# The last 512 rows of a sandwich layer in two halves, with their phases in turn, on eight cores

### Which function is being tuned?

```python
def attn(x):                                  # 16 heads of 64, S = 4096, D = 1024
    x = layernorm(x) * ln_gamma + ln_beta
    q, k, v = heads(x @ Wq), heads(x @ Wk), heads(x @ Wv)
    w = softmax(q @ k.T / 8)
    return merge(w @ v) @ Wo
def ffn(x):
    xp = shift_down_by_one_row(x)
    xr, xk = mu_r * x + (1 - mu_r) * xp, mu_k * x + (1 - mu_k) * xp
    return sigmoid(xr @ W_r.T) * (square(relu(xk @ W_k.T)) @ W_v.T)
x = x + layernorm(attn(layernorm(x)))
x = x + layernorm(ffn(layernorm(x)))
```

### What was edited?

Chunk 7 is cut into chunks 7 and 8 of 256 rows. The last items of attention run by query block, so that chunk 7's attention is whole before the last five items. The late groups get a new order, six banks, and a planner that goes on through the tail. In the tail the normed rows are turned by TensorE (groups x) instead of through HBM, ScalarE empties o, k and x and writes the two norms (D, E), and four weight buffers, where the pairs' keys and values of attention lay, are loaded once after the last attention batch. Queries are loaded by item in six slots.

```diff
+NC = 9
+TILE0 = [4 * c for c in range(8)] + [30]
+NTILE = [4] * 7 + [2, 2]
+MAIN_END = NB + 8
 def item_of(i):
...
+    if j >= 14 * P2:
+        return P1 + (j - 14 * P2) % P2, 14 + (j - 14 * P2) // P2
-TAIL_BANKS = 4
+TAIL_BANKS = 6
...
+    for c in range(8):
+        seq += tiles("o", c)
...
+            v = tiles("v", c - 1)
+            seq += keys(c - 1, 4, 8) + (v if c < 7 else v[:4] + turns(7) + v[4:])
+        seq += tiles("r", c) + (keys(c, 0, 4) if c < 7 else tiles("o", 8) + keys(7, 0, 8))
+    v = tiles("v", 7)
+    seq += v[:2] + turns(8) + v[2:] + keys(8, 0, 8) + tiles("r", 8) + tiles("v", 8)
...
+    for _name, _wc, _buf in (("wo", _c, _p), ("wv", _c - 1, _p), ("wr", _c, 1 - _p), ("wk", _c, _p)):
+        if _wc < 0 or (_c == 7 and _name in ("wr", "wk")):
             continue
...
+W_TAIL = ("wr", "wk", "wo", "wv")
+for _buf, _name in enumerate(W_TAIL):
+    for _wc in (7, 8):
+        W_OF.setdefault((_name, _wc), (2 + _buf, 1))
...
+ON_ACT = ("D", "E")
+RANK = {"D": 0, "ksq": 0, "Y": 1, "X": 1, "Z": 1, "os": 2, "B": 2, "C": 2, "C2": 2, "vs": 3, "E": 3}
...
+        if tail and waiting and group_may_go(waiting[0], b):
+            here = [waiting.pop(0)]
+            late[here[0][3:]] = b
...
+        if tail:
+            queue = sorted(queue + mixes, key=lambda what: RANK[what[0]])
...
-    wf_sb = [at("wf0_sb", CT * D, BF16, 131072), at("wf1_sb", CT * D, BF16, 147456)]
+    wf_sb = [at(f"wf{i}_sb", CT * D, BF16, o) for i, o in
+             enumerate((131072, 147456, 49152, 65536, 81920, 98304))]
...
+        def tail_weights(k):
+            e.wait_ge(s_sct, NU)
+            e.wait_ge(s_vs, NB)
+            for n in range(CT):
+                e.dma_start(out=wf_sb[2 + k][:, n * D:(n + 1) * D],
+                            in_=wf_hbm[W_TAIL[k]][:, n * D:(n + 1) * D]).then_inc(d_wl[2 + k], 16)
...
+            if b == NB + 3:
+                for k in range(len(W_TAIL)):
+                    tail_weights(k)
...
+            elif kind == "x":
+                n = rest[0]
+                e.wait_ge(s_mix, c)
+                e.wait_ge(s_fmm, g + 1)
+                e.activation(xnT3[:, 2 * n:2 * n + 2, 16:16 + tok(c)],
+                             bank(g).rearrange("p (c t) -> p c t", t=tok(c)), AF.Copy).then_inc(s_fea, 1)
...
+                e.activation(xn_sb[i % 2][:], T_sb[T_OF[("o", c, k)] % 4][:], AF.Identity, scale=d["rs"][1],
+                             bias=nb4_sb[:, i % 2:i % 2 + 1]).then_inc(s_xna, 1)
...
+                e.activation(t[:], t[:], AF.Identity, scale=d["rs"][2],
+                             bias=nb5_sb[:, i % 2:i % 2 + 1]).then_inc(s_n5a, 1)
...
+            if kind == "x":
+                for k in range(4):
+                    c = 2 * KIND_OF[g][2] + k // 2
+                    mm = e.matmul(bank(g)[:, k * 128:(k + 1) * 128], xn_sb[k % 2][:, c * 128:(c + 1) * 128],
+                                  ident_sb[:], start=True, stop=True)
+                mm.then_inc(s_fmm, 1)
```

More of the change, by code:

```diff
@@ L30, with tok, tile, chunk_end @@
 ATT_END = 8 * P1 * 16
+NC = 9
+TILE0 = [4 * c for c in range(8)] + [30]
+NTILE = [4] * 7 + [2, 2]
+MAIN_END = NB + 8
+def tok(c):
+    return 128 * NTILE[c]
+def tile(c, t):
+    return TILE0[c] + t
+def chunk_end(c):
+    return P1 * 16 + P2 * (TILE0[c] + NTILE[c]) // 2
 def item_of(i):
@@ L81, in make_groups, with tiles, turns, keys @@
                 pend = None
-    tiles = [(t, ec) for t in range(4) for ec in range(2)]
-    for c in range(NCH):
-        seq += [("o", c, t, ec) for t, ec in tiles]
+    def tiles(kind, c):
+        return [(kind, c, t, ec) for t in range(NTILE[c]) for ec in range(2)]
+    def turns(c):
+        return [("x", c, n) for n in range(4)]
+    def keys(c, lo, hi):
+        return [("k", c, f) for f in range(lo, hi)]
+    for c in range(8):
+        seq += tiles("o", c)
         if c == 0:
@@ L113, in make_groups @@
             flip = 1 - flip
-        if b + (6 if kind in ("o", "v", "r") else len(parts)) > NB + VLAG:
+        if late or b + (6 if kind in ("o", "v", "r") else len(parts)) > NB + VLAG:
             late = True
@@ L123, in make_groups @@
                 b += 1
-        groups.append((None if kind == "gap" else g, first, b - 1) + grp)
+        groups.append((None if kind == "gap" else g, first, None if late else b - 1) + grp)
         if kind != "gap":
@@ L138 @@
         ENDS.setdefault(_x[2], []).append(_x)
-ENDS_AT = {x[3:]: x[2] for x in GROUPS if x[1] is not None}
 LATE = [x for x in GROUPS if x[1] is None]
@@ L150 @@
 for _x in REAL:
-    _who = "a" if _x[3] == "r" or (_x[1] is None and _x[3] in ("o", "k")) else "d"
+    _acts = _x[3] in ("o", "k", "x")
+    _who = "a" if _x[3] == "r" or (_x[1] is None and _acts) else "d"
     _n[_who] += 1
@@ L168 @@
         TH_AT.setdefault(2 * _x[2] + 2, []).append(_x)
[L171 to L218, removed]
@@ L223 @@
 W_SEQ = []
-_p = 0
 _busy = [None, None]
[L226 to L229, removed]
+for _c in range(8):
+    _p = _c % 2
+    for _name, _wc, _buf in (("wo", _c, _p), ("wv", _c - 1, _p), ("wr", _c, 1 - _p), ("wk", _c, _p)):
+        if _wc < 0 or (_c == 7 and _name in ("wr", "wk")):
             continue
         W_SEQ.append((_name, _wc, _buf, _busy[_buf]))
-        _busy[_buf] = G_OF[{"wo": ("o", _wc, 3, 1), "wr": ("r", _wc, 3, 1), "wv": ("v", _wc, 3, 1),
-                            "wk": ("k", _wc, 7)}[_name]]
-    _p = 1 - _p
@@ L235 @@
-W_SEQ.append(("wv", NCH - 1, _p, _busy[_p]))
+        _end = NTILE[_wc] - 1
+        _busy[_buf] = G_OF[{"wo": ("o", _wc, _end, 1), "wr": ("r", _wc, _end, 1),
+                            "wv": ("v", _wc, _end, 1), "wk": ("k", _wc, 7)}[_name]]
 W_OF, _wn = {}, [0, 0]
@@ L276, in pieces @@
         return [("sq", grp[7], grp[0])]
-    out = []
     if kind == "k":
[L279 to L284, removed]
+        return [("ksq", grp[4], grp[5])]
+    if kind in ("o", "v"):
+        c, t, ec = grp[4:]
+        out = [("os" if kind == "o" else "vs", c, t, ec)]
+        if ec == 1:
+            out += [(stage, c, t) for stage in (("B", "C", "C2", "D") if kind == "o" else ("E",))]
+            if kind == "o" and t == NTILE[c] - 1 and c < 7:
+                out += [("X", c, k) for k in range(CT)]
+        return out
+    if kind == "r" and grp[4] < 7 and grp[5:] == (0, 0):
+        return [("Y", grp[4], k) for k in range(CT)] + [("Z", grp[4], 0)]
+    if kind == "x" and grp[5] == 3:
+        first, then = ("X", "Y") if grp[4] == 7 else ("Y", "X")
+        out = [(first, grp[4], k) for k in range(CT)] + [(then, grp[4], k) for k in range(CT)]
+        return out + [("Z", 7, 0)] if grp[4] == 7 else out
+    return []
 DELAY = {"B": (("os", 1), 2), "C": (("B", None), 0), "C2": (("C", None), 0), "D": (("C2", None), 2),
@@ L291, with at_batch @@
 FIRST = {"os": "B", "C": "D", "vs": "E"}
+TR_LAG = 3
+ON_ACT = ("D", "E")
+RANK = {"D": 0, "ksq": 0, "Y": 1, "X": 1, "Z": 1, "os": 2, "B": 2, "C": 2, "C2": 2, "vs": 3, "E": 3}
 def plan_pieces():
-    plan, mixes, queue = [], [], []
+    plan, mixes, queue, late = [], [], [], {}
+    waiting = [x for x in GROUPS if x[1] is None]
     put = {}
+    def at_batch(what):
+        return put.get(what, 4 * NB)
     def may_go(what, b):
         kind, c, k = what[0:3]
+        if kind == "X" and c < 7:
+            return (c == 0 or at_batch(("Z", c - 1, 0)) <= b) and \
+                at_batch(("D", c, NTILE[c] - 1)) + TR_LAG + tok(c) * 7 * (k + 1) // 2048 <= b
+        if kind == "Z":
+            return at_batch(("X", c, CT - 1)) <= b and at_batch(("Y", c, CT - 1)) <= b
@@ L300, in may_go @@
         if kind in DELAY:
             (before, ec), delay = DELAY[kind]
-            if put.get((before, c, k) if ec is None else (before, c, k, ec), NB * 2) + delay > b:
+            if at_batch((before, c, k) if ec is None else (before, c, k, ec)) + delay > b:
                 return False
[L304 to L308, removed]
-        room = 1.95 - (0.75, 1.1, 1.05, 1.05, 0.55, 0, 0, 0)[step]
+        i = tile(c, k) - 2
@@ new lines, in may_go, with group_may_go @@
+        return kind not in FIRST or i < 0 or any(
+            (FIRST[kind], c2, i - TILE0[c2]) in put for c2 in range(NC) if 0 <= i - TILE0[c2] < NTILE[c2])
+    def group_may_go(grp, b):
+        kind, c, *rest = grp[3:]
+        if kind == "o":
+            needs = [] if b >= MAIN_END + 3 else [("none", 0, 0)]
+        elif kind == "x":
+            needs = [("D", c, NTILE[c] - 1)] + ([("Z", 7, 0)] if c == 8 else [("Z", 6, 0)])
+        elif kind in ("r", "k"):
+            needs = [("X" if kind == "r" else "Y", c, CT - 1)]
+        else:
+            needs = [("ksq", c, CT - 1)]
+        if kind in ("o", "v") and T_OF[(kind, c, rest[0])] >= 4:
+            was, c2, t2 = T_KIND[T_OF[(kind, c, rest[0])] - 4]
+            needs.append(("D" if was == "o" else "E", c2, t2))
+        return all(at_batch(what) < b for what in needs)
@@ L310, in plan_pieces @@
+    b = 0
+    while b < MAIN_END + 1 or waiting or mixes or queue:
```

(218 more changed lines are left out.)

20 lines of the change are left out of this document (11 added, 9 removed).

### What does the profiler show before the change?

One profiled execution on the slowest core, in us unless ns is written; L12 is line 12 of the kernel. 1 busy time (PEld: TensorE's weight loads), 2 busy tenths in 40 slices (PEclk: granted clock), 3 DMA queues, 4 the chain that ended last, 5 costly groups with the idle time before them and its releaser, 6 DMA issues.

```text
span 2453.4 us, 113740 instructions; the slowest of 8 cores (2428.0 to 2453.4 us)
## 1 busy us (share of the span) xinstructions
PE 2232.7 (91%) x47370; PEld 1285.0 (52%) x47370; DVE 1303.3 (53%) x2433; ACT 2208.7 (90%) x2314; POOL 221.4 (9%) x369
## 2 busy tenths in 40 slices
PE   5999999999999999879799999899999999999847
PEld 3555555655555555435455555455555555555423
DVE  6534443444344444326437747647656656567474
ACT  5799999999999999999999999899998999999501
POOL 1211100000000010001001001001001001011021
PEclk9999999999999999999999999999999999999978
DMA  7754532201001222304124524525425325435374
GB/s 191 220 125 70 71 66 50 50 26 46 29 29 34 67 69 68 99 27 124 35 62 128 131 62 139 121 63 143 117 86 157 81 91 160 106 108 130 93 198 104
DMA packets 142992, 231.74 MB, mean 94 GB/s; under 512 B 47008, under 2 KB 79776, under 8 KB 139296
## 3 DMA queue, kind: packets, MB, share of 16 engines
q1 hardware_dynamic: 115712, 142.65, 20.4%
q0 software_dynamic: 26784, 81.82, 14.9%
HBM read 163.59 MB, written 75.50 MB: 97 GB/s over the span
## 4 chain that ended last, share of the span: by engine, by line
PE 83%; issue 5%; ACT 4%; DVE 3%; DVEq 2%; DMA 2%; SPq 0%; POOL 0%; ACTq 0%; POOLq 0%
PE ps L1159 28%; PE ps L1183 22%; PE ps L1200 21%; PE ps L1206 8%; ACT exp_sb L735 3%; PE ps L1037 1%; PE ps L1048 1%; DMA x_sb<-x 1%; PE ps L1027 1%; ACT rt_sb L721 1%; DVEq L901 0%; DVEq L884 0%; DVE st_sb L886 0%; DVEq L780 0%; DMA muk_c<-muk 0%
## 5 line engine op out<-in xcount | busy, mean ns | idle before, releaser
L735 ACT ACTIVATE exp_sb<-ps,bias_cols 128x1024 bf16<-128x1024 f32 x2048 | 2088.0, 1175 | 66.9 <-PE ps L1183 60.2
L1200 PE MATMUL ps<-exp_sb,v_sb 128*32 128x256 bf16 x16384 | 755.1, 276 | 12.9 <-issue 8.4
L1183 PE MATMUL ps<-q_sb,k_sb 64*128 64x256 bf16 x8192 | 654.4, 273 | 55.1 <-ACT exp_sb L735 41.8
L1206 PE MATMUL ps<-exp_sb,onesw 128*32 128x256 bf16 x8192 | 585.9, 274 | 15.9 <-issue 15.9
L1183 PEld LDWEIGHTS ps<-q_sb,k_sb 64*128 64x128 bf16 x8192 | 308.3, 94 | 517.2 <-issue 488.8
L1200 PEld LDWEIGHTS ps<-exp_sb,v_sb 128*32 128x32 bf16 x16384 | 345.6, 96 | 241.0 <-issue 234.8
L983 DVE COPY os_sb<-ps 128x512 f32<-128x512 f32 x128 | 88.4, 691 | 346.7 <-PE ps L1206 346.5
L993 DVE RECIPROCAL rec_sb<-rec_sb 128x128 f32<-128x128 f32 x256 | 244.0, 953 | 21.8 <-issue 0.4
L1206 PEld LDWEIGHTS ps<-exp_sb,onesw 128*32 128x32 bf16 x8192 | 223.5, 97 | 25.4 <-issue 19.4
L1159 PE MATMUL ps<-xs_sb,w2b_sb 128*32 128x512 bf16 x2560 | 174.0, 380 | 4.9 <-issue 3.6
L1159 PE MATMUL ps<-wf_sb,kact_sb 128*32 128x512 bf16 x2048 | 136.9, 387 | 31.8 <-DVE kact_sb L923 25.1
(11 more groups left out here) (101 smaller groups left out, 1611.9 us busy)
## 6 DMA issues: line engine op xcount, KB each, us to landing
out<-T_sb POOLq DMA_DIRECT2D x64, 512.0 KB, 5.4
x_sb<-x SPq DMA_DIRECT2D x32, 512.0 KB, 4.7
xs_sb<-xt_h SPq DMA_DIRECT2D x16, 1024.0 KB, 5.3
x_sb<-x POOLq DMA_DIRECT2D x32, 512.0 KB, 4.4
wf_sb<-wo_b SPq DMA_DIRECT2D x64, 256.0 KB, 5.6
wf_sb<-wr_b SPq DMA_DIRECT2D x64, 256.0 KB, 5.5
wf_sb<-wk_b SPq DMA_DIRECT2D x64, 256.0 KB, 6.5
wf_sb<-wv_b SPq DMA_DIRECT2D x64, 256.0 KB, 6.7
```

The source lines that it names most:

```text
L735: e.activation(exp_sb[:, (u % EB) * 1024:(u % EB + 1) * 1024], ps[:, (u % SC) * 1024:(u % SC + 1) * 1024], AF.Exp, bias=bias_cols[:, k:k + ...
L1183: mm = e.matmul(ps[:, o + h * 512 + kt * 256:o + h * 512 + kt * 256 + 256], k_at(p, (2 * (u % 16) + kt) * 128, 128)[64 * h:64 * h + 64, :] ...
L1200: e.matmul(ps[32 * j:32 * j + 32, 6 * 512:6 * 512 + 256], v_at(p, 2 * (u % 16) + kt, j), exp_sb[:, eo:eo + 256], start=(u % 16 == 0 and kt ...
L1206: mm = e.matmul(ps[32 * j:32 * j + 32, 6 * 512 + 256:7 * 512], onesw[:], exp_sb[:, eo:eo + 256], start=False, stop=(u % 16 == 15), tile_po ...
```

### What were the times without the change?

| | before |
|---|---|
| median of 3 runs, us | 2449.5 (2447.48 to 2597.72) |
| the profiled execution's own time, us | 2454.92 |
| its span (slowest core, 6), us | 2453.4 |
| spans of the 8 cores, us | 2428.0 to 2453.4 |
| TensorE busy | 2232.7 us (91%) |
| ScalarE busy | 2208.7 us (90%), of it 2088.0 us exponentials |
| VectorE busy | 1303.3 us (53%) |
| last exponential ends, us from the start | 2303 |

### What was predicted before the run?

ScalarE and TensorE were taken to hold the kernel until the last exponential, then TensorE's late groups and waits and VectorE's pace. Terms 17 - 26 - 8 = -17 us, perhaps 2 back, gave 2434 us, range 2412 to 2455.

### Did it help?

Run time went up by 1.9%.

| | before | after |
|---|---|---|
| median of 3 runs, us | 2449.5 | 2497.44 |
| ratio to the runs of before | | 1.019, 95% interval 1.0145 to 1.0236 |
| span of the profiled execution, us | 2453.4 (core 6) | 2495.8 (core 1) |
| start of the last exponential, mean over the 8 cores | 2288.0 | 2304.2 |
| tail: mean span of the cores less that start | 152.4 | 180.2 |

The cores' mean spans (2440.4 and 2484.4 us) differ by 44.0 us: 16.2 us were lost before the last exponential, 27.8 us behind it.

The account below looks back on a forecast made before the run.

Parts of the forecast that it names:

- The stretch up to the last exponential stays within a few microseconds: Up to 2303 us: ScalarE and TensorE hold the kernel, filler order stays to chunk 6, so only a few microseconds' change.
- The output weights stand behind four whole weights, 11 us on the path: Tail: 20 us of issue ahead on SyncE's queue move chunk 7's o from 2322 to about 2333 us.
- Of 34 us of waits for VectorE I keep 8: Tail: most of TensorE's waits for squared keys (18.1 us) and mixed rows (15.7 us) go; 8 us stay.
- 6 us of added groups: Tail: 42 full groups, 16 half-width key groups and 8 turns make 92 us of TensorE work, 6 more.
- VectorE's two norms: Tail, value phases and end: VectorE loses two norms, worth about 8 us.
- residual rows delayed behind the 8 MB: Tail, slower case: the burst delays these rows and VectorE's fixed order makes TensorE wait in every phase; about 2465 us.

### Why was the prediction wrong?

The forecast was 2434 us, a gain of some 15 us; measured were 2497.44 us against 2449.5. The main cause is where the change puts bulk weight loads among the transfers of SyncE's queue, in two places: 2 MB of gate weights just ahead of each chunk's transposed loads, and 8 MB, the four weight buffers loaded once after the last attention batch, ahead of the first late output weights. With that queue alone put in another order (the transposed loads ahead of the gate weights as before; the late groups' weights all from those four buffers, in the order of need, which also spares two loads) the same change took 2436.54 us, 0.9941 of the kernel before (0.9926 to 0.9956). The new order of the groups and of VectorE's pieces did not slow the kernel there.

**"The stretch up to the last exponential stays within a few microseconds": this step failed.** The list of filler groups there is indeed the same, but the change put the transposed loads behind the 2 MB of gate weights on SyncE's queue, so that these weights are issued 4.5 us before a chunk's last store of normed rows and no longer 14 us behind it. The store, on GpSimd's queue, then took 6.8 us to land and not 2.4 (2.5 with the loads moved back), and the transposed loads, which wait for it, started that much later; and VectorE's new order wants them 7.8 us behind the store, where the old one wanted them 13.4 us behind it. VectorE works in a fixed order and waited for them 16.4 us in the mean over cores, so the copy that empties the attention bank came late, and TensorE's wait for that copy rose from 3.5 to 21.0 us. The last exponential started 16.2 us later. With the loads moved back and nothing else, it started 24.5 us earlier than in the change, and the kernel took 2469.11 and 2472.38 us. The prediction put no price on either in this stretch: the kernel before shows no wait of VectorE for these loads, but a wait of zero tells nothing of how much room there is.

**"The output weights stand behind four whole weights, 11 us on the path": right mechanism, mis-sized term.** The mean wait for them went from 8.1 to 27.9 us, so 20 us and not 11. I had counted 20 us of issue for the 8 MB and then the time that a lone weight takes; measured on the slowest cores were 22.0 us for the issues ahead, 8.0 us in place of 5.0 to issue the weight itself, and 9.0 us in place of 7.1 until its last piece landed. And I had not counted the second load of the same kind: the value weights of chunk 6, which go into the same buffer, are issued only after the output groups are done, behind the last attention load; TensorE waited another 7.3 us for them. Putting the 8 MB behind the first load showed the link: the first wait fell to 6.0 us and the second rose to 24.9, with the tail only 4.7 us shorter. Serving all late groups from the four buffers, which spares 4 MB, took 34 us off the tail (179.1 to 144.9 us with VectorE's old order, 179.2 to 144.2 with the new one).

The Trainium skill's page "DMA: Bandwidth & Descriptors", section "Queues, rings and completion order", says that each DMA engine takes the descriptors of one issuing engine's ring in their order. This case's traces agree: the last attention store, 64 KB on SyncE's queue, landed 1.6 us after its issue in the kernel before, and 12.0 us after it in the changed kernel (core 1 of both), where it was issued right behind the 8 MB. They can't tell that order from DMA engines that are merely busy.

**"Of 34 us of waits for VectorE I keep 8": this step failed too, and the slowdown hid it.** With the weights out of the way there remain 13.5 us for squared keys, 7.8 and 6.9 us for mixed rows and 3.0 us for normed rows, 31.2 in the mean, where the kernel before has 17.7 us for squared keys and 16 us for the phase of mixed rows (on half its cores the trace puts the latter down to the weights that land at that time). The interleaved groups gave the waits new places. One is plain in the changed kernel's ScalarE timeline (core 1; start, us, operation, idle before):

```profile
2422.58 0.38 ACT L836 ACTIVATE kact_sb<-ps 128x256 bf16<-128x256 f32 x1 [0.49 <-PE ps L1300]
2428.31 1.24 ACT L859 ACTIVATE T_sb<-T_sb,nb_sb,rs_sb 128x1024 f32<-128x1024 f32 x1 [5.34 <-DVE nb_sb L1104]
2429.46 0.36 ACT L836 ACTIVATE kact_sb<-ps 128x256 bf16<-128x256 f32 x1
```

A final norm, moved to ScalarE, waits 5.34 us for its bias in front of the next keys, which TensorE had done. That this order is the cause of the 11.2 us wait for the squared keys is read from the trace; it wasn't tried alone.

The sum for the tail was 6 us of added groups, 11 for the weights, 26 off the waits and 8 off for VectorE's two norms, -17 in all. Measured, in the mean over cores, TensorE's waits for the output and value weights grew by 27.1 us, its other waits fell by 5.3, and what is left grew by 6.0: 27.8 us longer, and no sign of the 8 us for the norms. The sum also gave no price to what follows a wait: on core 1 of the changed kernel, right after the 6.9 us wait for the value weights, 28 matmuls took 2.68 us at a granted clock of 0.50, the lower of its two levels (1.2 GHz), while 120 took 6.00 us at 1.00 shortly before. How much of the 6.0 us that is remains open. The slowdown that I had named as possible, by residual rows delayed behind the 8 MB, did not come about: VectorE's wait for them in the tail went from 5.6 to 0.8 us.

The two misses in the tail add up. With the weights out of the way the tail is 144 to 145 us against 152.4, a gain of 8 us where the sum without its weight term promised 28. That 2436.54 us with the queue in order lies near the forecast is in part luck: the attention part also ended 8 us earlier there than in the kernel before, which I had not forecast, and single executions scatter that far (two kernels with the same attention part ended it 7.9 us apart).

### What carries over to other kernels?

A queue that one engine issues in program order is a resource like an engine's time: for every transfer that a change adds or moves, list what then stands behind it, and who waits for that. Look at the other queues too: a small store on GpSimd's queue took 6.8 us in place of 2.4 with 2 MB just issued on SyncE's. A bulk load "once and early" is late for whatever is queued after it; put the first needed piece first and let nothing small and urgent follow it. Where an engine works in a fixed order, a transfer that just arrives in time has no visible wait in the profile: compare when it lands with when it is used, before and after. Here some 4 us more on the way, and 5.6 us less until the use, held up work that has nothing to do with it.

### What was not expected of the hardware?

- A load of 256 KB (8 to a weight) took SyncE mostly 0.42 to 0.43 us to issue while the queue was short, but up to 1.60 us within the 8 MB and 2.63 us right behind them. The second tail weight took 7.53 us for its 8 pieces (the third and fourth 4.73 and 4.79), and with 8 MB just issued another weight took 13.37 us. The issuing engine is itself held up at times; by what, the traces don't show.
- Time that TensorE spends waiting for nothing that the profile shows ("issue") between 1000 us and the last exponential was 17.6 and 18.9 us in the mean over cores in the two kernels with the transposed loads early and VectorE's new order. It was 25.4 and 27.2 us in the two with that order and the loads late, and 24.8, 27.2 and 30.9 us in those with the old order (two of the experiments, and the kernel before). It goes with the 8 us by which the attention part ended earlier in the first two. Why is open; no run was made for it.
